# Attention splits dropped, output products reordered and LoRA folded into the linear weight in a one-core layer kernel

**Profile.** One profiled execution on the slowest core, in us unless ns is written; L12 is line 12 of the kernel. 1 busy time (PEld: TensorE's weight loads), 2 busy tenths in 40 slices (PEclk: granted clock), 3 DMA queues, 4 the chain that ended last, 5 costly groups with the idle time before them and its releaser, 6 DMA issues.

```text
span 660.1 us, 11648 instructions
## 1 busy us (share of the span) xinstructions
PE 633.9 (96%) x3766; PEld 522.6 (79%) x3766; DVE 454.8 (69%) x1009; ACT 430.3 (65%) x926; POOL 412.3 (62%) x382
## 2 busy tenths in 40 slices
PE   8899899999999999999999999999889999999997
PEld 7787778888897888888888888888645998888753
DVE  4544586786768677866867786677877589656632
ACT  4565587656956784876578477747843489777640
POOL 1571088739846983886498378828943269986530
PEclk9899999999999999999999999999998999999999
DMA  9511002101010210101020101101650686466000
GB/s 302 181 33 65 0 5 94 65 2 68 28 66 1 97 66 0 65 33 65 1 97 9 56 2 65 65 2 64 267 243 1 219 318 251 153 247 274 35 0 17
DMA packets 14508, 59.76 MB, mean 91 GB/s; under 512 B 2112, under 2 KB 7104, under 8 KB 8560
## 3 DMA queue, kind: packets, MB, share of 16 engines
q1 hardware_dynamic: 14448, 59.01, 24.2%
HBM read 58.75 MB, written 0.26 MB: 89 GB/s over the span
## 4 chain that ended last, share of the span: by engine, by line
PE 74%; DVE 9%; POOL 6%; issue 5%; ACT 5%; DMA 1%; SPq 0%; DVEq 0%; POOLq 0%; ACTq 0%
PE bank L1264 16%; PE bank L1266 16%; PE bank L1265 16%; PE bank L1374 9%; PE bank L1469 4%; POOL xn L592 4%; PE bank L1511 3%; DVE cacc L1180 2%; PE bank L1327 2%; DVE top L1006 2%; PE bank L1574 2%; PE bank L1388 1%; DMA pe_in<-in_ctx_t 1%; PE bank L1272 1%; DVE pe_in L1022 1%
## 5 line engine op out<-in xcount | busy, mean ns | idle before, releaser
L1264 PE MATMUL bank<-wkv_hi,kv_hi 128*128 128x256 f32 x544 | 155.4, 286 | 2.8 <-DVE junk L979 2.6
L592 POOL TENSOR_TENSOR xn<-xn,pe_in 128x512 f32<-128x512 f32 x112 | 152.2, 1359 | 8.8 <-ACT pe_in L755 4.5
L1266 PE MATMUL bank<-wkv_hi,kv_lo 128*128 128x256 f32 x544 | 153.8, 283 | 0.0
L1265 PE MATMUL bank<-wkv_lo,kv_hi 128*128 128x256 f32 x544 | 153.5, 282 | 0.0
L749 ACT ACTIVATE pe_in<-bank,k_rs 128x512 f32<-128x512 f32 x136 | 93.2, 685 | 89.5 <-DVE top L1006 74.8
L1264 PEld LDWEIGHTS bank<-wkv_hi,kv_hi 128*128 128x128 f32 x544 | 103.2, 190 | 8.4 <-DVE junk L979 3.5
L1006 DVE SCALAR_TENSOR_TENSOR top<-bank,k_rs,top 128x512 f32<-128x512 f32 x128 | 95.5, 746 | 17.5 <-PE bank L1266 15.9
L1265 PEld LDWEIGHTS bank<-wkv_lo,kv_hi 128*128 128x128 f32 x544 | 103.3, 190 | 4.7
L552 POOL TENSOR_TENSOR wx_lo<-wx_raw,wx_hi 128x512 fp32r<-128x512 f32 x60 | 80.6, 1345 | 39.3 <-ACT wx_hi L694 38.5
L1266 PEld LDWEIGHTS bank<-wkv_hi,kv_lo 128*128 128x128 f32 x544 | 103.3, 190 | 0.0
L755 ACT ACTIVATE pe_in<-pe_in 128x512 f32<-128x512 f32 x136 | 85.8, 635 | 21.2 <-DVE pe_in L1022 21.2
(11 more groups left out here) (182 smaller groups left out, 1288.4 us busy)
## 6 DMA issues: line engine op xcount, KB each, us to landing
w_in<-in_w_xbc SPq DMA_DIRECT2D x12, 1024.0 KB, 7.0
wx_raw<-in_wq SPq DMA_DIRECT2D x8, 1024.0 KB, 4.9
wx_raw<-in_wo SPq DMA_DIRECT2D x8, 1024.0 KB, 4.8
w_in<-in_w_gate SPq DMA_DIRECT2D x8, 1024.0 KB, 5.0
w_in<-in_w_out SPq DMA_DIRECT2D x8, 1024.0 KB, 5.0
wkv_raw<-in_wkv SPq DMA_DIRECT2D x8, 512.0 KB, 3.4
pe_in<-in_ctx_t SPq DMA_DIRECT2D x7, 512.0 KB, 8.9
gate<-in_norm_w SPq DMA_DIRECT2D x1, 2048.0 KB, 7.2
```

Source lines behind the costliest of these rows:

```text
L592: nc.gpsimd.tensor_tensor(xn[:, :], before, pe_in[:, j, :], ALU.add).then_inc(sum_ok, 1)
L1264: nc.tensor.matmul(dst, a_hi, b_hi, start=start, stop=False)
L1265: nc.tensor.matmul(dst, a_hi, b_lo, start=False, stop=False)
L1266: return nc.tensor.matmul(dst, a_lo, b_hi, start=False, stop=stop)
```

**Timings so far.**

- median of 3 runs (lowest to highest): 660.54 us (660.34 to 660.63)
- the profiled execution: its time, its span: 661.8 us, 660.1 us
- busy: TensorE, VectorE, ScalarE, GpSimd: 96%, 69%, 65%, 62%
- mean granted TensorE clock: 0.992
- granted clock from 504.9 to 514.0 us: 0.65
- key and value projections end (group 6, tile 8): about 469 us
- group 7's values begin, second norm begins, state-space block's last product ends: 488.1, 514.5, 646.6 us

**Computes.**

```python
x = x + xattn(layernorm(x), ctx)     # 32 query heads, 8 key/value groups, 2048 + 128 keys, RMS-normed q and k
x = x + mamba(layernorm(x))          # gated state-space block, 8 groups of 8 heads, width 4096
x = x + ffn(layernorm(x))            # one linear layer with a LoRA term:

def ffn(x, weight, bias, lora_A, lora_B, starts):
    y = x @ weight.T + bias
    seg = searchsorted(starts, arange(B), side='right') - 1
    idx = clip(seg - 1, 0, 2)
    lo = (x @ lora_A[idx].T) @ lora_B[idx].T        # rank 16, three adapters
    return y + where(seg > 0, lo, 0)
```

**Change tried.** Five value tiles are no longer split: the last four of group 6, and tile 3 of group 0. Group 6's four output products are placed differently, two of them in other PSUM banks, and VectorE adds the last two at tile 13 of group 7 instead of tile 0; GpSimd takes two more sums of group 7 from VectorE. The LoRA term is no longer computed from the rows: four products A^T B (with B's rows masked) run after group 7's output products, ScalarE copies them out, GpSimd adds the linear weight to them in step 6 of the state-space block, and ScalarE and GpSimd split the sum in step 7. The linear layer is then one split product of centred rows, and the root of the variance is applied at the end. The fills shrink from 16 to 2 and from 10 to 6.

```diff
-POOL_SUMS_LAST = 8
+POOL_SUMS_LAST = 10
...
+            BIG += [("linear", 0)] if t == MG - 2 else []
             BIG += [("out", t - 3)] if t >= 3 else []
-        BIG += [("linear", 0)]
...
         def wo_bank(g, h):
-            return bank[(0, 1, 3, 4)[h]] if g == GROUPS - 1 else (key_bank, small_bank)[h % 2]
+            if g == GROUPS - 1:
+                return bank[(0, 1, 3, 4)[h]]
+            if g == GROUPS - 2 and h >= 2:
+                return bank[h + 1]
+            return (key_bank, small_bank)[h % 2]
...
         def splits(g, j):
-            return g < GROUPS - 1 and j in SPLIT_TILES
+            if g == GROUPS - 2:
+                return j in SPLIT_TILES and j < 10
+            return g < GROUPS - 2 and j in SPLIT_TILES and (g > 0 or j > 4)
...
-        CLOCK_FILL = (14, 16, 10)
+        CLOCK_FILL = (14, 2, 6)
... SyncE
+            sp.wait_ge(wo_ok, GROUPS)
+            sp.dma_start(lora_a_rows, lora_a).then_inc(lora_in, 16)
+            sp.dma_start(lora_b_rows, lora_b).then_inc(lora_in, 16)
             sp.wait_ge(kv_done, TILES * GROUPS)
... GpSimd
+            def linear_weights():
+                m = BIG.index(("linear", 0))
+                pool.wait_ge(w_in_in[m % 8], 16 * (m // 8 + 1))
+                pool.wait_ge(lw_out, DC)
+                for c in range(DC):
+                    nc.gpsimd.tensor_tensor(lw[:, c, :], lw[:, c, :], w_in[m % 8][:, c, :], ALU.add).then_inc(lw_ok, 1)
+
+            def linear_lo():
+                for c in range(DC):
+                    pool.wait_ge(wg_hi_ok, DC * MG + c + 1)
+                    nc.gpsimd.tensor_tensor(wg_lo[0][:, c, :], lw[:, c, :], wg_hi[0][:, c, :], ALU.subtract)\
+                        .then_inc(wg_lo_ok, 1)
...
                 if t + 2 < MG:
                     gate_lo(t + 2, range(DC))
+                if t == MG - 2:
+                    linear_weights()
+                if t == MG - 1:
+                    linear_lo()
... ScalarE
+            def lora_out(c):
+                act.wait_ge(lora_done, c + 1)
+                nc.scalar.activation(lw[:, c, :], lora_bank(c)[:, :], ACT.Copy).then_inc(lw_out, 1)
...
+            for c in range(DC - 1):
+                lora_out(c)
             nc.scalar.activation(neg_a[:, :], alog[:, :], ACT.Exp).then_inc(sp_act, 1)
...
             hi_part(xnt_hi[:, :, :].rearrange("p c n -> p (c n)"), bank[0][:, :], xnt_hi_ok)
+            lora_out(DC - 1)
...
+                if t == MG - 1:
+                    act.wait_ge(blk_done, blocks_to("gate", MG - 2))
+                    for k in range(DC):
+                        act.wait_ge(lw_ok, k + 1)
+                        hi_part(wg_hi[0][:, k, :], lw[:, k, :], wg_hi_ok)
             act.wait_ge(ln_tp, 3)
-            nc.scalar.activation(xnt[:, :, :].rearrange("p c n -> p (c n)"), bank[0][:, :], ACT.Copy).then_inc(xnt_ok, 1)
+            for half in range(2):
+                c = slice(2 * half, 2 * half + 2)
+                hi_part(xnt_hi[:, c, :].rearrange("p c n -> p (c n)"), bank[0][:, 2 * half * P:(2 * half + 2) * P], xnt_hi_ok)
... VectorE
-                    if g >= 1 and j == 0:
+                    if g >= 1 and j == (TILES - 4 if last else 0):
                         added(g - 1, 2)
                         added(g - 1, 3)
...
-            layernorm_statistics()
-            layernorm_rows(3)
-            dve.wait_ge(ffn_in, 16 * FFN_LOADS)
... (mask of the adapters: moved to group 0)
-            dve.wait_ge(la_done, 1)
-            nc.vector.tensor_scalar(lt[:, :], bank[1][0:AR, 0:Q], lmask[:, 0:1], None, ALU.mult).then_inc(lt_ok, 1)
+            link(nc.vector.bn_stats(stats[:, :], res[:, :]))
+            link(nc.vector.bn_aggr(mv[:, :], stats[:, :]))
+            nc.vector.tensor_scalar(xn[:, :], res[:, :], mv[:, 0:1], None, ALU.subtract).then_inc(ln_out, 1)
+            nc.vector.tensor_scalar(mv[:, 1:2], mv[:, 1:2], LN_EPS, None, ALU.add).then_inc(ln_var, 1)
+            dve.wait_ge(ffn_in, 16)
+            nc.vector.tensor_tensor(res[:, :], res[:, :], lbias[:, :], ALU.add).then_inc(res_final, 1)
+            dve.wait_ge(xnt_hi_ok, 3)
+            lo_part(xnt_lo[:, :, :].rearrange(flat), bank[0][:, :], xnt_hi[:, :, :].rearrange(flat), xnt_lo_ok)
+            dve.wait_ge(res_final, 2)
             dve.wait_ge(ffn_done, 1)
-            nc.vector.tensor_tensor(fin[:, :], bank[2][:, :], res[:, :], ALU.add).then_inc(fin_ok, 1)
+            dve.wait_ge(ln_rs, 3)
+            nc.vector.scalar_tensor_tensor(out=fin[:, :], in0=bank[2][:, :], scalar=rstd[:, 0:1], in1=res[:, :],
+                                           op0=ALU.mult, op1=ALU.add).then_inc(fin_ok, 1)
... TensorE
                     if g >= 1 and j == 0:
-                        projected(g - 1, 2)
+                        if g < GROUPS - 1:
+                            projected(g - 1, 2)
                         projected(g - 1, 3)
...
+                if g == GROUPS - 2:
+                    projected(g, 0)
                 if more:
                     shift_spread(g + 1)
                 for n in kv_between(g)[2:]:
                     keys_values(n)
+                if g >= 0 and g != GROUPS - 2:
+                    projected(g, 0)
                 if g >= 0:
-                    projected(g, 0)
                     projected(g, 1)
+                if g == GROUPS - 2:
+                    projected(g, 2)
...
+            pe.wait_ge(lb_ok, 1)
+            pe.wait_ge(nm_ok, GROUPS)
+            pe.wait_ge(o_lo_ok, GROUPS)
+            for c in range(DC):
+                if c == DC - 1:
+                    pe.wait_ge(res_ok, HPG * GROUPS + 1)
+                nc.tensor.matmul(lora_bank(c)[:, :], wx_raw[:, 0, c * P:(c + 1) * P], lora_b_rows, start=True, stop=True)\
+                    .then_inc(lora_done, 1)
             keep_clock(CLOCK_FILL[1])
...
-            product(bank[1][0:AR, 0:Q], lambda c: la[:, c, :], lambda c: xnt[:, c, :]).then_inc(la_done, 1)
-            w = big("linear", 0)
+            pe.wait_ge(wg_lo_ok, DC * (MG + 1))
+            for pair in range(2):
+                pe.wait_ge(xnt_hi_ok, 2 + pair)
+                for c in range(2 * pair, 2 * pair + 2):
+                    nc.tensor.matmul(bank[2][:, :], xnt_hi[:, c, :], wg_hi[0][:, c, :], start=c == 0, stop=False)
+                    nc.tensor.matmul(bank[2][:, :], xnt_hi[:, c, :], wg_lo[0][:, c, :], start=False, stop=False)
+            pe.wait_ge(xnt_lo_ok, 2)
             for c in range(DC):
-                nc.tensor.matmul(bank[2][:, :], xnt[:, c, :], w[:, c, :], start=c == 0, stop=False)
-            pe.wait_ge(lt_ok, 1)
-            nc.tensor.matmul(bank[2][:, :], lt[:, :], lb[:, :], start=False, stop=True).then_inc(ffn_done, 1)
+                last = nc.tensor.matmul(bank[2][:, :], xnt_lo[:, c, :], wg_hi[0][:, c, :], start=False, stop=c == DC - 1)
+            last.then_inc(ffn_done, 1)
```

More of the change, by code:

```diff
@@ L89, in perceiver_program @@
         dskip = sb("dskip", [P, MH])
+        lst = sb("lst", [AR, 4], I32)
+        lstf = sb("lstf", [AR, 4])
+        lcnt = sb("lcnt", [AR, 1])
+        lrow = sb("lrow", [AR, 1])
+        lmask = sb("lmask", [AR, 4])
         bank = [st.enter_context(nc.psum_tensor(f"bank{n}", [P, 512], F32)) for n in range(8)]
@@ L164, in perceiver_program @@
         xd = [sb(f"xd{n}", [P, GW]) for n in range(2)]
-        la = sb("la", [P, DC, AR])
-        lb = sb("lb", [AR, DM])
+        lw = sb("lw", [P, DC, DM])
         lbias = sb("lbias", [P, DM])
[L168 to L173, removed]
         fin = sb("fin", [P, DM])
@@ L276, in perceiver_program @@
         res_final = sem("res_final")
-        la_done = sem("la_done")
-        lt_ok = sem("lt_ok")
+        picks_in = sem("picks_in")
+        lora_in = sem("lora_in")
+        lmask_ok = sem("lmask_ok")
+        lb_ok = sem("lb_ok")
+        lora_done = sem("lora_done")
+        lw_out = sem("lw_out")
+        lw_ok = sem("lw_ok")
         ffn_done = sem("ffn_done")
@@ L281, in perceiver_program @@
         out_done = sem("out_done")
-        SMALL_LOADS, FFN_LOADS = 6, 5
+        SMALL_LOADS = 6
         BIG = [("bc", n) for n in range(BC_BLKS)]
@@ L302, in wo_bank, with lora_bank @@
         def wo_bank(g, h):
-            return bank[(0, 1, 3, 4)[h]] if g == GROUPS - 1 else (key_bank, small_bank)[h % 2]
+            if g == GROUPS - 1:
[3 more added lines that the diff above has]
+            return (key_bank, small_bank)[h % 2]
         sums_bank = shift_bank[:, 0:HPG]
+        lora_a_rows, lora_b_rows = wx_raw[:, 0, :], wx_raw[:, 1, :]
+        def lora_bank(c):
+            return bank[(5, 6, 7, 4)[c]]
         def batch_tiles(b):
@@ L477, in _ @@
                 sp.dma_start(dst, src).then_inc(small2_in, 16)
+            sp.dma_start(lst[:, :], starts.broadcast_to([AR, 4])).then_inc(picks_in, 16)
+            sp.dma_start(lrow[:, :], picks).then_inc(picks_in, 16)
             for p in (1, 2):
@@ L515, in _ @@
             sp.wait_ge(res_ok, HPG * GROUPS + 1)
+            sp.wait_ge(lora_done, DC)
```

(40 more changed lines are left out.)

**Effect.** About level: a run takes 0.37% less time than it did.

| | before | changed |
|---|---|---|
| median (lowest to highest) of 7 runs | 660.54 us (658.45 to 661.62) | 657.34 us (656.91 to 659.74) |
| profiled execution: time, span | 661.8, 660.1 us | 659.74, 658.0 us |
| mean granted clock there | 0.992 | 0.989 |

The ratio is 0.9963 (95% interval 0.9949 to 0.9977): faster by 0.37%, some 2.4 us by the ratio and 3.2 us by the medians, against 5.9 us forecast.

The account below looks back on a forecast made before the run. Taking each stretch by what ends last (GpSimd's sums in group 6, VectorE's additions holding up TensorE in group 7, the tail's chain), it summed -1.7 - 1.9 + 0 - 4.4 + 2.1 = -5.9, so 654.7 us, range 652.0 to 657.8.

Parts of the forecast that it names:

- The step that failed: Start of group 7: two residual additions leave VectorE, two sums go to GpSimd, all later tiles start earlier: -1.9 us.
- Group 6's unsplit tiles: End of group 6: GpSimd's last four sums go from 1.57 back to 1.28 us each: -1.7 us.
- The slip of the last groups: Last two state-space groups: four roundings and four subtractions stand before the second-last group's root: +2.1 us.
- The tail: After the last groups: LoRA products and root wait leave the chain, linear product becomes twelve split passes: -4.4 us.
- The second norm: Second norm: eight LoRA passes and two fills replace sixteen fills of 3.97 us in all: 0.

Follow-up runs that it names:

- attention part alone: Kernel before with only the five tiles unsplit, group 6's output products placed anew and two sums moved to GpSimd, no LoRA folding: 658.59 us, ratio 0.9982.
- LoRA part alone: Changed kernel with splits, group 6's output products and sums put back as before, LoRA folding and new tail kept: 660.73 us, ratio to before 1.0015.

**Why the prediction was too high.**

The direction was right; the size was not: 5.9 us were forecast, and 3.2 us (medians) or 2.4 us (ratio, 1.5 to 3.4) came. The median of 657.34 us lies just inside the range of 652.0 to 657.8.

**The main cause of the outcome.** The changed linear layer takes 3.7 us less from the residual's last addition to the end (13.4 to 9.7 us), and the unsplit tiles of group 6 take 1.4 us less up to group 7's maxima where the clock holds (49.6 us with fill products in TensorE's wait at the turn to group 7, 51.0 us with those tiles split again). Against that, the split of the folded weight delays the last state-space groups by 2.2 us. With 0.4 us from group 0, 0.2 from the groups between, 0.3 lost in the second norm and 0.1 in group 7, the sum is -3.1 us, and the medians say -3.2. That they agree so well is partly luck: the sum takes groups 6 and 7 from the kernel with the fills, whose clock held. In the changed kernel's own trace, where the clock fell at the turn, these two stretches are -0.1 and +0.8 instead of -1.4 and +0.1 us, and the sum is -1.1.

**The step that failed: group 7, forecast -1.9 us, measured +0.1 with the clock held and +0.8 in the changed kernel's trace.** The forecast had two late additions leave VectorE's way at the group's start, so that all tiles come earlier, and let two sums go to GpSimd. The first half is true: with the clock held the value products end 18.5 us after the maxima instead of 19.6 (502.46 - 483.97 in the kernel with fills against 504.87 - 485.28). But the value products do not end the group; VectorE's sums do, and TensorE's wait of 1.28 us for them stood already in the trace before. With its two additions moved in front of them, and with GpSimd summing beside two of them, its five sums take 5.7 us where seven took 6.2. TensorE's wait before the row sums grew from 1.28 to 2.46 us and ate the lead. These 2 us are most of the 2.7 us that the forecast was too high by the medians. Putting the sums back to eight on GpSimd left the time where it was (ratio 0.9964 against 0.9963): VectorE's sum took 0.69 us alone and 1.57 beside GpSimd's, whose own sum took 1.53 there instead of 1.28. One operation that the forecast did not have also stands in VectorE's way at the group's start, the masking of B's rows (0.77 us); no run takes it out alone.

The Trainium skill, page "SBUF — State Buffer", section "Who interferes with whom", says that the two engines contend only over a pair of ports that they share, that this pair is an exclusive lock, and that a VectorE instruction with two SBUF inputs contends with a GpSimd instruction that reads SBUF. By that rule the handed-over sums come back as waits, and the trace agrees: 1.57 us beside, 0.69 alone.

**The clock at the turn was left out.** TensorE, now earlier, waits 1.42 us for GpSimd's last sum of group 6, its weight loads 2.25 us instead of 0.55, and in the changed kernel's trace the granted clock is then 0.66 over 10 us. Five fill products in that wait kept it at 1.00, and group 7's values began 6.2 instead of 8.5 us after the row sums began. The other traces agree: in all four kernels in which TensorE waited 1.42 to 1.46 us there, the clock fell (0.66 to 0.84 over 10 to 11 us), and in the four with at most 0.46 us it did not. From group 6's maxima to group 7's row sums it took 71.4 to 72.6 us with the fall, 70.5 us with the fills and 71.9 us before. So in an execution with the fall, idleness of TensorE at this place costs 0.9 to 2.0 us. The Trainium skill's page "TensorE: Matmul & The Clock Gate", section "What's actually happening", has the clock set by how busy TensorE has lately been, and the run with the fills agrees.

Whether it is part of the usual shortfall is open. For it speaks that the kernel with the sums put back to eight, as fast as the changed one, had a mean clock of 0.992 in four of five executions and 0.990 in the fifth, while the kernel before, timed beside it, had 0.995 in 14 of 23; its median was 659.7 us at 0.995 and 661.4 us at 0.992. Against it speaks that the median did not improve with the fills (ratio 0.9968 against 0.9963).

**Group 6's unsplit tiles, forecast -1.7, measured -1.4 with the clock held.** Right in mechanism: GpSimd's sums ended last, and four of them went from 6.28 to 5.52 us once VectorE no longer subtracted beside them. The forecast set a pace that includes the gaps between sums (6.28 us / 4 = 1.57) against the duration of one sum without a gap (1.28 us), so that four sums gave 1.2 us; at a like pace (5.52 / 4 = 1.38) they gave 0.8 us, about the 0.3 us that the term was too high. The sum that it took as undisturbed did have a subtraction of VectorE beside it, which waited (1.12 us instead of 0.69). In the changed kernel's own trace the clock's fall took nearly all of this term (50.9 instead of 51.0 us).

**The slip of the last groups, forecast +2.1, measured +2.2.** Shown: with ScalarE's roundings and GpSimd's subtractions placed behind the last group's root, the stretch from the state-space block's first product to the last addition went from 130.06 back to 127.87 us (127.85 before the change), and the kernel's ratio went from 0.9963 to 0.9939.

**The tail, forecast -4.4, measured -3.7.** All named pieces left the chain. The split product's first pass began 0.1 us after ScalarE's first half copy and during the second, as reckoned, and the twelve passes took 3.0 us from there (651.72 to 654.71), not twelve times 0.23. From the first product to the final addition the tail is 2.7 us shorter (5.8 to 3.1 us), where the forecast's lengths give 3.1; without the root's wait the centred rows come 0.8 us sooner, and the half copy gave 0.1 us.

**The second norm, forecast 0, measured +0.3.** The LoRA passes and the two fills ended 0.3 us later than the sixteen fills. In the changed kernel's trace the first of the eight passes still ran at 1.2 GHz (0.85 us to the next one), the others at 2.4 GHz (0.43 us apart).

**Group 0, not in the forecast.** Two effects nearly cancel. The attention part alone, whose only edit in group 0 is tile 3's unsplit product, shortened the group by 1.64 us; the four small mask operations, moved from the tail into group 0 beside GpSimd's sums, cost 1.27 us of it (57.20 against 55.93 us), and 1.95 us in the kernel that kept the split. The traces of the attention part alone and of the whole change show the cause: VectorE's instructions stand at the same times after group 0's maxima in both, within 0.01 us, up to the mask, and 2.9 us later behind it, of which 1.26 us are left at the next maxima. I had taken them for free because they took 0.15 us each in the tail. Together with the 2.2 us of the last groups, that is why the LoRA part alone gained nothing (ratio 1.0015, 0.9997 to 1.0033) despite its shorter tail.

What stays open: how the clock differs from execution to execution outside the profiled ones, and thus how much of the shortfall the turn's clock makes up, and about 0.8 us between the medians and the ratio.

**What to carry to other kernels.**

Before counting an earlier start, find what ends the stretch: here TensorE came earlier and waited longer, because the sums behind it were the end. Sums on SBUF data were not made faster here by sharing them out between VectorE and GpSimd, and even tiny VectorE operations stood better where GpSimd was idle. Moving work off a serial tail into a loaded loop is worth its saving only behind the loop's own last dependency: the same eight instructions, two steps later, were worth 2.2 us.

**What the runs showed of the hardware.**

- VectorE operations of 48 x 4 elements or fewer took 0.54, 1.21, 0.15 and 1.02 us in a stretch in which GpSimd summed and subtracted, and 0.15 to 0.16 us where it was idle; with tile 3 split as well, the first took 1.24 us.
- A VectorE sum of two 128 x 512 operands took 1.57 us beside a GpSimd sum and 0.69 us alone; GpSimd's took 1.53 instead of 1.28 us.
- The granted clock fell to 1.2 GHz after a wait of TensorE of only 1.42 us followed by one-column products, with TensorE busy up to that wait, and so it did in all four kernels with such a wait (1.42 to 1.46 us); with five fill products in it (a wait of 0.46 us left) it did not. A wait of 1.19 us in the kernel before, 3 us ahead of the same row sums and followed by 512-column products, did not bring it down.
- The same code up to group 0's maxima took 76.2 to 79.8 us in five profiled executions, so a span's difference of 2 us between two traces says nothing by itself.
